# A new static plan for two causal attentions of a four-stage network, operands kept across stages, and early loads at the stage boundaries

## What was changed

First, q and k of each (group parity, chunk) get tiles of their own, and the first chunk's tiles, the first two chunks' `y`, `inverse` and `x` of the dense stages, and `wp` are allocated once for the whole program. `projections` and `dense` (mid) load the first chunk of the next attention before their last stores; each attention loads the projection weight and the first two chunks of the next dense stage in its next to last group. The attention then issues only chunk 1 at its start and chunks 2 and 3 from the list. Second, the row of maxima goes out in 4 DMAs for each chunk instead of 8. Third, the plan: its durations are other ones, its weights differ between att_a and att_b, it counts no entry and no exit between two products that follow each other, it lets products of complete blocks come while S of another block is open, and the maxima may run ahead of the scores by 0.51 (att_a) and 0.56 (att_b) of a group instead of 0.75.

```diff
 PAIRS = 4
+FIRST_LOADS = 16 * 4 * PAIRS
+Y_LOADS = 16 * 2 * KT
+NEXT_LOADS = 16 + 2 * (Y_LOADS + 16)
 HALF = PAIRS * HD
 ECHOIC, DECAY_LENGTH = 16, 512
 SPAN = DECAY_LENGTH - 1
 BAND = SPAN // P + 1
 DECAY_COLS = (BAND + 1) * P
-SEEN, ROW, SUMS = 290.0, 6000.0, 9000.0
-URGENT, WEIGH, APART, AHEAD = 60.0, 0.0, 6, 0.75
-PATIENCE = (500.0, 0.0, -600.0, -2000.0)
+SEEN, ROW, SUMS, LAST_SUMS = 290.0, 6000.0, 16000.0, 7000.0
+STRIPS, ENTER, LEAVE = 1 / 0.6, 80.0, 129.0
+MAXIMUM, FAR, EXP = 75.0, 690.0, (60.0, 0.84)
+TUNED = {True: (100.0, 2, 0.51, (800.0, 200.0, 200.0, 300.0), 0.1, False),
+         False: (30.0, 4, 0.56, (500.0, 200.0, 200.0, 300.0), 0.2, False)}
 HEADS = (0, 2, 1, 3)
...
                     if not last or c + 2 < NC:
                         load(b, c + 2)
+                    if last and c == NC - 1:
+                        sp.wait_ge(stored[0], STORE * (B * NC // 2))
+                        load_first_chunk(sp, keep, dram, first_in)
                     store(b, c)
 
...
     def __init__(self, decayed, mbanks, ebanks, buffers, wd):
         self.decayed, self.buffers, self.wd = decayed, buffers, wd
+        self.urgent, self.apart, self.most, self.patience, self.weigh, self.closed_first = TUNED[decayed]
...
         for c in range(NC):
-            self.loaded[0, c] = 5000.0 * c
+            self.loaded[0, c] = 8000.0 * c
+            for r in range(PAIRS if c > 1 else 0):
+                self.soon(8000.0 * (c - 1) + 1600.0 * r, "L", 0, c, r)
...
     def run(self, a, start, columns):
+        self.strips = False
         self.issued = max(start, self.free[a], self.issued)
         self.free[a] = self.issued + 20.0 + columns / 2.4
...
 
     def product(self, start, kind, v, columns):
         g, c, kb = self.visits[v]
-        self.issued = start
-        self.free = [start + 180.0 + columns * 8 / 2.4 / 2] * 2
+        self.strips, self.issued = True, start + columns * STRIPS
+        self.free = [self.issued + LEAVE] * 2
         self.items.append((kind, g, v, c, kb))
         if kind == "PV":
-            self.done[v] = self.free[0] + SEEN
+            self.done[v] = self.issued + SEEN
             if kb == near(c, self.decayed)[-1]:
...
         half = lambda a: max(self.free[a], self.issued)
-        both = max(self.free) + 90.0
+        both = self.issued if self.strips else max(self.free) + ENTER
         if self.open:
             a = HEADS[self.open[0] % GH] // (GH // 2)
-            yield half(a), half(a) - URGENT, self.subtract, ()
+            yield half(a), half(a) - self.urgent, self.subtract, ()
         for a in range(2):
-            if self.used[a] == len(self.streams[a]) or self.used[a] - self.used[1 - a] >= APART:
+            if self.used[a] == len(self.streams[a]) or self.used[a] - self.used[1 - a] >= self.apart:
                 continue
             g, c, qb, h, piece = self.streams[a][self.used[a]]
             ahead = self.count / M_UNITS - self.scores / (len(self.visits) / GROUPS * GH)
-            if (g, c) in self.loaded and ahead < AHEAD:
+            if (g, c) in self.loaded and ahead < self.most:
                 start = max(half(a), self.m_free[self.count % len(self.m_free)], self.loaded[g, c])
-                yield start, start + WEIGH * max(0.0, self.dve - start), self.maximum, (a,)
+                yield start, start + self.weigh * max(0.0, self.dve - start), self.maximum, (a,)
         if self.scores < GH * len(self.visits) and len(self.open) < 2:
             v, k = self.scores // GH, self.scores % GH
             g, c, kb = self.visits[v]
             if (g, c) in self.rows and v - self.closed < self.buffers:
...
-                yield start, start + WEIGH * max(0.0, self.act - start), self.score, ()
-        if self.open:
+                yield start, start + self.weigh * max(0.0, self.act - start), self.score, ()
+        if self.open and self.closed_first:
             return
         for kind, v, ready in (("PO", self.summed, self.weights), ("PV", self.closed, self.decays if self.decayed else self.weights)):
-            if kind == "PO" and not self.decayed or GH * (v + 1) > self.scores - 0 * len(self.open):
+            if kind == "PO" and not self.decayed or GH * (v + 1) > self.scores - len(self.open):
                 continue
             if kind == "PV" and self.decayed and v >= self.summed:
                 continue
             g, c, kb = self.visits[v]
             a, z, _ = band_columns(c, kb)
             first = kb == near(c, self.decayed)[0]
+            if kind == "PO" and first and self.closed < v:
+                continue
             start = max(both, self.issued, ready[v], self.kept if first and (kind == "PO" or not self.decayed) else 0.0)
             waiting = self.scores // GH - v
-            yield start, start + PATIENCE[max(0, min(waiting, len(PATIENCE)) - 1)], self.product, \
+            yield start, start + self.patience[max(0, min(waiting, len(self.patience)) - 1)], self.product, \
...
+def load_pair(eng, dram, g, c, r, k_too, q_too, loaded):
+
+    src = dram["qk"].rearrange("b h q g (j d) t -> b g h q d j t", d=HD)[g // NG, g % NG]
+    for a in range(2):
+        rows, heads = slice(HALF * a + HD * r, HALF * a + HD * (r + 1)), slice(GH // 2 * a, GH // 2 * (a + 1))
+        for t, half in ((k_too, src[r % 2, 1]), (q_too, src[r // 2, 0])):
+            if t is not None:
+                eng.dma_start(t[rows, :, :].bitcast(F32), half[:, heads, c * CH:(c + 1) * CH]).then_inc(loaded, 16)
+
+
+def load_first_chunk(eng, keep, dram, loaded):
+
+    for r in range(PAIRS):
+        load_pair(eng, dram, 0, 0, r, keep["k_first"], keep["q_first"], loaded)
+
+
+def load_y(eng, y, inverse, dram, b, c, loaded):
+
+    rows = dram["y"][b].rearrange("g (j s) t -> (g j) s t", s=STRIP)
+    for k in range(KT):
+        heads = slice(k * H // KT, (k + 1) * H // KT)
+        eng.dma_start(y[:, k, :], rows[heads, 0:HD, c * CH:(c + 1) * CH]).then_inc(loaded, 16)
+        eng.dma_start(inverse[:, k, :], dram["inverse"][b, c, heads, :].unsqueeze(1).to_broadcast([H // KT, HD, CH]))\
+           .then_inc(loaded, 16)
+
+
+def load_next(eng, keep, dram, x_src, w, loaded):
+
+    eng.dma_start(keep["wp"][:, :, :], w.rearrange("(t p) n -> p t n", p=P)).then_inc(loaded, 16)
+    for c in range(2):
+        load_y(eng, keep["y"][c], keep["inverse"][c], dram, 0, c, loaded)
+        eng.dma_start(keep["x"][c][:, :, :], at(x_src, 0, c)).then_inc(loaded, 16)
+
+
+def attention(nc, name, decayed, x_src, w, keep, dram):
...
-        kop = sb("kop", [P, 2, GH // 2, T], F32R)
-        qop = sb("qop", [P, 2, NC, GH // 2, CH], F32R)
+        others = [(par, c) for par in range(2) for c in range(NC)][1:]
+        kop = {(0, 0): keep["k_first"], **{x: sb(f"kop{x[0]}{x[1]}", [P, GH // 2, CH], F32R) for x in others}}
+        qop = {(0, 0): keep["q_first"], **{x: sb(f"qop{x[0]}{x[1]}", [P, GH // 2, CH], F32R) for x in others}}
...
-            for c in range(NC):
-                for r in range(PAIRS):
-                    load(sp, 0, c, r, True, False)
+            sp.sem_inc(qk_in[0][0], QK_LOADS)
+            for r in range(PAIRS):
+                load(sp, 0, 1, r, True, False)
...
-                    for a in range(2):
-                        row = mx[HALF * a:HALF * a + 1, g % 2, c, :, :].bitcast(F32)
-                        row = row.rearrange("o j (t k i) -> o (j t) k i", t=TB, k=P // SQUARE)
-                        for k in range(P // SQUARE):
-                            units = slice(SQUARE * k + SQUARE // 2 * a, SQUARE * k + SQUARE // 2 * (a + 1), SPREAD)
-                            sp.dma_start(row[:, :, k, :], mrow[units, c, :].bitcast(F32)).then_inc(m_in[c], 16)
+                    row = mx[0:P:HALF, g % 2, c, :, :].bitcast(F32).rearrange("o j (t k i) -> o (j t) k i", t=TB, k=P // SQUARE)
+                    for k in range(P // SQUARE):
+                        sp.dma_start(row[:, :, k, :], mrow[SQUARE * k:SQUARE * (k + 1):SPREAD, c, :].bitcast(F32))\
...
+                if item == ("SU", GROUPS - 2, 0):
+                    for i in range(2):
+                        sp.wait_ge(y_out[i], Y_DMAS * (NG * NC // 2 + 1))
+                        sp.wait_ge(s_out[i], 16 * (NG * NC // 2 + 1))
+                    load_next(sp, keep, dram, x_src, w, next_in)
+            sp.wait_ge(next_in, NEXT_LOADS)
...
-            for c in range(NC):
-                for r in range(PAIRS):
-                    load(act, 0, c, r, False, True)
             act.sem_inc(e_weights, EBANKS)
             act.sem_inc(f_done, MBANKS)
+            for r in range(PAIRS):
+                load(act, 0, 1, r, False, True)
...
-        wp = sb("wp", [P, KT, D], F32)
+        wp, y, inverse, x = (keep[n] for n in ("wp", "y", "inverse", "x"))
         w1s, w2s = sb("w1_signs", [P, KT, FF], F32R), sb("w2_signs", [P, HT, D], F32R)
-        y, x = sb("y", [P, 2, KT, CH], F32), sb("x", [P, 2, TB, D], F32)
-        inverse = sb("inverse", [P, 2, KT, CH], F32)
...
-            load_y(0)
```

(71 more changed lines are left out.)

21 lines of the change are left out of this document (8 added, 13 removed).

## The computation

```python
x = x + attn_a(layernorm(x))     # x: (2, 2048, 256); each line is one step of the network
x = x + ffn(layernorm(x))
x = x + attn_b(layernorm(x))
x = x + ffn(layernorm(x))        # the output

def attn_a(x):                   # 16 heads of 16 columns
    q, k, v = split(x @ W_attn)
    att = softmax(where(causal, q @ k.T / sqrt(16), -inf))
    return (att * decay) @ v @ W_proj     # decay[i, j]: 1 for a lag i - j below 15, then falling, 0 from lag 511 on
def attn_b(x):                   # 16 heads of 16 columns
    q, k, v = x @ Wq + bq, x @ Wk + bk, x @ Wv + bv
    att = softmax(where(causal, q @ k.T / sqrt(16), -inf))
    return layernorm(att @ v @ Wo + bo) * gamma + beta
def ffn(x):                      # w1: (1024, 256), w2: (256, 1024), sign weights with a mean per row
    h = gelu(x @ binarize(w1).T + b1)
    return h @ binarize(w2).T + b2
```

## Where the time went without the edit

| what | value |
|---|---|
| median of the timed runs | 2627.32 us (2624.24 to 2630.41) |
| the profiled execution's own time | 2634.41 us |
| span of the profile | 2632.7 us, 49993 instructions |
| mean granted TensorE clock | 0.939 |
| busy PE / DVE / ACT / POOL | 2354.9 (89%) / 1933.3 (73%) / 1470.5 (56%) / 1025.8 (39%) |
| DMA | 188.72 MB, mean 72 GB/s |

### Profiler output for the unedited kernel

How to read it: one execution, slowest core, us unless ns; L and a number is a source line. 1 busy time by engine, 2 the same in 40 slices (tenths; PEclk the granted TensorE clock), 3 DMA queues, 4 the chain that set the end, 5 groups by cost and what they waited for, 6 DMA issues and landing times. The chain is left out here.

```text
span 2632.7 us, 49993 instructions
## 1 busy us (share of the span) xinstructions
PE 2354.9 (89%) x16288; PEld 1350.9 (51%) x16288; DVE 1933.3 (73%) x4826; ACT 1470.5 (56%) x3293; POOL 1025.8 (39%) x1269
## 2 busy tenths in 40 slices
PE   4969999999989999939997599999999999992887
PEld 2534554555545555427774355554554544542666
DVE  5648888888888888417663499998888885913886
ACT  1217585776858687513332156767777777770333
POOL 0036787888787876921221100110110110013552
PEclk8969998999999999969998689999999999996999
DMA  4662031221303120053422620312212213004211
GB/s 153 260 136 70 16 76 32 60 58 39 86 10 82 36 57 10 10 155 105 145 97 97 121 74 6 87 45 52 72 38 74 58 35 90 6 14 142 88 40 33
DMA packets 165490, 188.72 MB, mean 72 GB/s; under 512 B 72944, under 2 KB 96240, under 8 KB 164464
## 3 DMA queue, kind: packets, MB, share of 16 engines
q1 hardware_dynamic: 159984, 175.55, 22.9%
q10 hardware_dynamic: 5248, 9.97, 1.8%
HBM read 114.37 MB, written 69.99 MB: 70 GB/s over the span
## 5 line engine op out<-in xcount | busy, mean ns | idle before, releaser
L842 POOL TENSOR_TENSOR att_a_wd<-att_a_wt,decay 128x256 f32<-128x256 f32 (+3 forms) x896 | 753.0, 876 | 225.5 <-ACT att_a_wt L870 214.6
L870 ACT ACTIVATE att_b_wt<-att_b_ps 128x512 f32<-128x512 f32 (+3 forms) x1280 | 588.7, 541 | 282.9 <-PE att_b_ps L1002 279.6
L910 DVE TENSOR_REDUCE att_a_mpart<-att_a_pm 128x1 f32<-128x512 f32 x768 | 494.4, 682 | 71.3 <-PE att_a_pm L982 70.2
L910 DVE TENSOR_REDUCE att_b_mpart<-att_b_pm 128x1 f32<-128x512 f32 x768 | 493.6, 683 | 69.3 <-PE att_b_pm L982 67.0
L870 ACT ACTIVATE att_a_wt<-att_a_ps 128x512 f32<-128x512 f32 (+3 forms) x896 | 408.1, 514 | 181.8 <-PE att_a_ps L1002 179.3
L995 PE MATMUL att_b_ps<-att_b_qop,att_b_kop 64*128 64x512 f32 (+3 forms) x1280 | 433.9, 410 | 14.9 <-DMA att_b_mx<-att_b_mrow 10.7
L982 PE MATMUL att_b_pm<-att_b_kop,att_b_qop 64*128 64x512 f32 (+3 forms) x1280 | 412.5, 422 | 22.1 <-DMA att_b_kop<-qk 19.2
L982 PE MATMUL att_a_pm<-att_a_kop,att_a_qop 64*128 64x512 f32 (+3 forms) x1280 | 358.2, 446 | 46.2 <-DMA att_a_kop<-qk 18.4
L852 POOL TENSOR_SCALAR_AFFINE_SELECT att_b_wt<-att_b_wt 128x512 f32<-128x512 f32 x128 | 81.6, 637 | 815.1 <-ACT att_b_wt L870 815.1
L1002 PE MATMUL att_b_ps<-att_b_mx,ones_row 64*128 64x512 f32 (+3 forms) x1280 | 386.4, 368 | 0.0
L982 PEld LDWEIGHTS att_a_pm<-att_a_kop,att_a_qop 64*128 64x128 f32 x1280 | 171.8, 192 | 292.6 <-DVE att_a_mpart L910 141.7
(11 more groups left out here) (167 smaller groups left out, 3019.6 us busy)
## 6 DMA issues: line engine op xcount, KB each, us to landing
att_a_kop<-qk SPq DMA_DIRECT2D x256, 64.0 KB, 2.9
att_b_kop<-qk SPq DMA_DIRECT2D x256, 64.0 KB, 2.8
att_a_qop<-qk SPq DMA_DIRECT2D x224, 64.0 KB, 2.9
att_b_qop<-qk SPq DMA_DIRECT2D x224, 64.0 KB, 2.8
qk<-qkv_a_qk_hi SPq DMA_DIRECT2D x8, 1024.0 KB, 4.0
qk<-qkv_a_qk_lo SPq DMA_DIRECT2D x8, 1024.0 KB, 5.9
y<-att_a_y SPq DMA_DIRECT2D x32, 256.0 KB, 2.2
qk<-mid_qk_hi SPq DMA_DIRECT2D x8, 1024.0 KB, 4.2
```

The lines of the kernel that those rows point to most:

```text
L842: pool.tensor_tensor(wd[:, v % WD, h, a:z], wt[:, v % buffers, h, a:z], keep["decay"][:, u:u + z - a], ALU.mult).then_inc(w_decayed, 1)
L870: act.activation(wt[:, v % buffers, h, a:CH], pe_[:, n % EBANKS, 0:CH - a], ACT.Exp)\
L910: dve.tensor_reduce(mpart[:, g % 2, c, piece, u:u + 1], pm[:, n % MBANKS, 0:w], AX.X, ALU.max, negate=True).then_inc(m_reduced, 1)
```

## Forecast, written ahead of the run

The prediction took idle stretches at the four stage boundaries and TensorE's order of work inside the attentions as the bounds. 2627 - 68 (boundaries) - 70 (attentions) = 2489 us, 8 times in 10 between 2420 and 2560.

## Measured

New time over old: 0.9655, so faster.

The changed kernel takes 2537.19 us (2528.55 to 2545.83), against 2627.32 us before: a ratio of 0.9655, 95% interval 0.9607 to 0.9703, so 90 us faster. The profile's span is 2544.1 us against 2632.7 us.

What follows compares the result with a forecast made beforehand.

Steps and rivals of the forecast that it cites:

- Boundaries: Idle stretches at the four stage boundaries: with operands already in SBUF, transfers leave the path and about 68 us go.
- Attentions: Inside both attentions: joining a third to a half of the separate products, plus less empty VectorE time, counted as 70 us.
- TensorE is occupied almost without a gap: Inside the attentions, 130.33 of 132 us busy mid att_a: what TensorE spares is gained until VectorE binds.
- The smaller lead of the maxima: In att_b: it fills VectorE's empty tail, some 15 us more.
- New DMAs in the attention: Inside the attention: with the halved maxima rows, said to be off the path or worth a few microseconds.
- The way to end slower: Both attentions lose 8% of 1850 us through misjudged durations holding PSUM banks and weight buffers: about 2700 us; slower by over 2% 0.02.

## Afterwards

### Why the prediction was right in its direction and too large in its gain

The forecast was 2489 us (2420 to 2560), faster; measured were 2537 us. The cause of the 90 us is twofold and was separated by runs: early loads, lasting tiles and the maxima's rows in 4 DMAs with the old plan gave 2581.8 us (ratio 0.9842), the new plan with the old loads 2594.6 us (ratio 0.9901). What the 4 DMAs give by themselves was not run.

**Boundaries: mechanism right, net 68 us forecast, about 42 measured.** The forecast took the four waits of TensorE at the stage boundaries (16.5, 27.1, 17.8 and 26.4 us) and left 8 us of the long and 2 us of the short ones. The gaps shrank by 49.4 us. The long ones keep 10.1 us each, as estimated within about 2 us. The short ones keep 11.7 and 8.1 us instead of 2 us each, 15.8 us more than the forecast left: 11.4 of the 16.5 us and 7.7 of the 17.8 us that looked like a wait for q and k stay with no load to wait for, up to the queue's first step behind the barrier. Then the end stage gave 7.3 us back, a term the forecast did not have: bo, gamma and beta, once covered by the slower load of y, now end last and hold the first `z` (the first addition behind the output projection) for 5.5 us.

**Attentions: 70 us forecast, 45 measured, and the step from turns to time failed.** The forecast priced each separate product at 0.2 us for the turn between scores and products, and had a third to a half of them joined, 50 to 75 us. The plan's lists hold 634 unbroken sequences of products instead of 711: 77 turns, 15 us at that price and 10 us at the 0.13 us that a joined pair spares in the trace. And the price does not decide: with the old weights under the new durations there are 516 sequences, and the kernel takes 2626.1 us, 89 us more than the changed one. What decides is when a step is put into the fixed list, which every engine walks in order. With the old patience alone (a product that waits is pulled forward) the kernel takes 2641.7 us, 104 us more: in a stretch of att_b subtractions run alone in one half of the rows, and in att_a the clock is at its lower level for 172 us instead of 68 us. The trace before had a sign of it, which the forecast did not read: how long VectorE idles in front of its reductions until TensorE's scores come. Before (us in total, times, longest us):

```profile
DVE att_a_pm L914 <- PE att_a_pm L982: 88.5, 110, 9.9
DVE att_a_mpart L910 <- PE att_a_pm L982: 70.2, 102, 3.4
```

After:

```profile
DVE att_a_mpart L953 <- PE att_a_pm L1025: 71.4, 115, 13.3
DVE att_a_pm L957 <- PE att_a_pm L1025: 43.9, 80, 2.1
```

That is 158.7 us before and 115.3 us after, and att_a became 37.2 us shorter. Over all kernels run here these sums follow att_a's length, with small exceptions: 168.9 us with the old weights (att_a 987.2 us), 165.9 us with the old patience (971.2 us), 148.7 us with the early loads and the old plan (966.3 us), 130.4 us with the old durations (940.3 us), 119.2 us with the new plan and the old loads (926.9 us), 94.7 us with the next stage's loads behind the last group's (911.0 us). VectorE has the same steps in all of them, so a shorter stage must show less idle time somewhere; these rows say whose results it idles for. In att_b they follow it less well (107.3 us before, 92.2 us after), and the waits of the weight loads order neither. Which of the other weights do how much is open.

In att_b the 7.7 us are what is left of more: at the same subtraction, counted from the stage's start, the changed kernel is 24 us ahead of the one before until it meets its new wait of 11.4 us. About 11 us of such a lead come from the early loads, as with the old plan. For att_a the stage's numbers do not allow such a split: chance alone made one list 12 us longer there in one execution than in another.

**"TensorE is occupied almost without a gap" was a misreading.** 130.33 of 132 us busy looked like a bound, so that what TensorE spares would be gained. But a row of a 512-column score lasts 0.39 us whether the next start follows after 0.23 us, as behind a pair, or after 0.38 us, as behind a matmul alone in its half, so a full row of matmuls can hold very different amounts of work: 919 matmul records with the old patience and 987 in the changed kernel filled 124.63 and 124.86 of 125 us in the same stretch at clock 1.00. The Trainium skill, in "Perfetto Trace Analysis", section "Tensor Engine Instruction", says that the profiler estimates a matmul's end rather than observing it. The trace agrees: rows of 0.39 us overlap where starts are 0.23 us apart.

**The smaller lead of the maxima** was to give 15 us in att_b's tail. From the last maximum's scores to the last product att_b took 60.9 us before and 54.1 us after, 6.8 us less, and 60.7 us with the early loads and the old plan; in att_a that tail grew from 49.9 to 52.8 us.

**New DMAs in the attention were called off the path; they were on it.** The 11 loads for the next dense stage stood in the sync queue ahead of part of the last group's q and k, and TensorE waited 12.6 us in att_a and 11.4 us in att_b. Issued behind them instead, with nothing else changed, the kernel took 2509.9 us, 27 us less (ratio to before 0.9550, 0.9519 to 0.9581), both waits were gone and the gaps were the same. These 27 us are more than half of the 48 us between forecast and result. They are the two waits, 24.0 us, and some 3 us of lower clock behind them.

**Products while scores are open** did nothing: neither list of the changed kernel holds one. Its weights never make such a product the cheapest next step, so this part of the change left the order as it was. With the old patience 57 products of att_a come so; since the patience differs there too, their price is open.

**The way to end slower** (misjudged durations, about 2700 us) did not come about for the change as it is, but parts of the plan that do not fit each other do cost time: all with the early loads, the new durations with the old weights are 89 us slower than with the new ones, and 44 us slower than old durations with old weights. The new weights do not need the new durations in the same way: with the old ones they take 2551.7 us, 14.5 us more, which is hardly clear of the scatter.

### What to carry to other kernels

An early load leaves the path only if nothing that is needed sooner stands behind it in its queue: put it behind the last urgent load, and look at which small load ends last once the large one is gone. Before a wait at a stage boundary is booked as a transfer, split off the stores and the barrier that stay. Where several engines walk one fixed order, do not judge it by busy shares or turns alone: read how long the next engine idles for TensorE's results, whether the halves run in pairs, and where the granted clock falls. Try the constants and the weights of a scheduler in all their pairings, since a better set of one can lose with the old set of the other. And before a stage of one trace is compared with that of another, lay both side by side and take out the places where an execution stands by chance.

### What was not expected of the hardware

A 64 KB load that landed in 3.1 us took 6.2 us when issued right behind eleven loads with y, the broadcast inverse sums and x; one issue in that queue took 3.58 us there instead of 0.42 us. A small addition on VectorE (128x32) took 5.1 us in one execution and 0.44 us in another at the same place of the same list, and with the lower clock behind it set TensorE back by 6.7 us. The clock was at its lower level for 34 us with TensorE 9.67 of 10 us busy ahead of it. And a TensorE whose rows show 99.7% busy (124.63 of 125 us) still had room for 7% more matmuls (987 against 919 records) at the same granted clock.
